# Causal mask moved from TensorE to VectorE, base and up products regrouped, and new instruction orders in a two-layer transformer kernel

**Profiler page.** The page is one execution under the profiler, slowest core; times in us unless marked ns, Lnnn a source line. Parts: engine busy times, 40 slices in busy tenths (PEclk is TensorE's granted clock), DMA queues, the critical chain, the costliest instruction groups (busy, mean ns, idle before and its releaser), DMA issues.

```text
span 693.7 us, 13382 instructions
## 1 busy us (share of the span) xinstructions
PE 647.0 (93%) x4432; PEld 574.0 (83%) x4432; DVE 581.3 (84%) x1892; ACT 434.3 (63%) x922; POOL 321.0 (46%) x857
## 2 busy tenths in 40 slices
PE   2677789999999999999999999999999999999994
PEld 2566669898989989898989989898989989887874
DVE  1575788898999989898998989898998989888672
ACT  2425475576857677676857677676857677565621
POOL 1335552464463545555454545555554535523311
PEclk9978999999999999999999999999999999999997
DMA  6000000001010000101010000101010000000001
GB/s 235 16 0 17 0 17 1 17 1 32 1 32 1 18 16 1 32 1 31 1 32 1 25 8 1 32 1 31 2 32 1 16 1 7 11 0 16 16 1 30
DMA packets 18692, 12.79 MB, mean 18 GB/s; under 512 B 704, under 2 KB 18240, under 8 KB 18368
## 3 DMA queue, kind: packets, MB, share of 16 engines
q1 hardware_dynamic: 18624, 11.95, 5.5%
HBM read 7.75 MB, written 4.19 MB: 17 GB/s over the span
## 4 chain that ended last, share of the span: by engine, by line
PE 84%; DVE 7%; ACT 4%; POOL 2%; issue 1%; DMA 1%; SPq 0%; ACTq 0%; POOLq 0%; DVEq 0%
PE bank L579 17%; PE bank L358 10%; PE bank L359 10%; PE bank L360 10%; PE bank L367 9%; PE bank L474 3%; PE bank L437 2%; PE bank L499 2%; PE bank L462 2%; PE bank L447 2%; PE bank L507 2%; PE bank L418 2%; PE bank L545 2%; PE bank L526 1%; PE bank L532 1%
## 5 line engine op out<-in xcount | busy, mean ns | idle before, releaser
L579 PE MATMUL bank<-whole,hid 128*128 128x128 f32 x1152 | 152.4, 276 | 0.3 <-DVE hid L1399 0.2
L579 PEld LDWEIGHTS bank<-whole,hid 128*128 128x128 f32 x1152 | 143.3, 192 | 5.5 <-issue 1.0
L940 ACT ACTIVATE silu<-bank 128x512 f32<-128x512 f32 x144 | 86.0, 597 | 77.9 <-PE bank L360 76.3
L358 PE MATMUL bank<-x3T_hi,w_hi 128*128 128x512 f32 x288 | 125.5, 436 | 0.5 <-POOL x3T_lo L1718 0.5
L359 PE MATMUL bank<-x3T_lo,w_hi 128*128 128x512 f32 x288 | 114.0, 396 | 0.0
L360 PE MATMUL bank<-x3T_hi,w_lo 128*128 128x512 f32 x288 | 113.7, 395 | 0.0
L1389 DVE TENSOR_TENSOR gu<-silu,bank 128x512 f32<-128x512 f32 x128 | 87.4, 682 | 16.2 <-PE bank L360 13.3
L1399 DVE TENSOR_TENSOR hid<-gu,bank 128x512 f32<-128x512 f32 x128 | 86.4, 675 | 2.7 <-PE bank L579 0.7
L1678 POOL TENSOR_TENSOR moment<-stats 128x4 f32<-128x4 f32 x192 | 33.7, 209 | 88.1 <-DVE stats L1200 58.6
L1664 POOL TENSOR_TENSOR qk<-rope_c,rope_s 128x512 f32<-128x512 f32 x32 | 41.5, 1306 | 63.6 <-DVE rope_s L1162 63.6
L1678 POOL TENSOR_TENSOR rstd<-moment,whole 128x4 f32<-128x4 f32 x64 | 65.3, 1020 | 5.0
(11 more groups left out here) (211 smaller groups left out, 1591.0 us busy)
## 6 DMA issues: line engine op xcount, KB each, us to landing
x_in<-x SPq DMA_DIRECT2D x16, 256.0 KB, 2.7
out<-x SPq DMA_DIRECT2D x16, 256.0 KB, 2.2
whole<-w_whole SPq DMA_DIRECT2D x1, 1198.5 KB, 5.7
w_raw<-w SPq DMA_DIRECT2D x1, 1152.0 KB
w_raw<-w SPq DMA_DIRECT2D x1, 546.0 KB, 6.8
whole<-w_whole SPq DMA_DIRECT2D x16, 32.0 KB
whole<-w_whole SPq DMA_DIRECT2D x1, 64.0 KB
```

The source lines that it names most:

```text
L358: mm(out, wh, mh, start=True, stop=False)
L579: last = mm(tile(YB, t), tile(hid[:, c % 2], t), whole[:, a:a + P], start=c == 0 and t == 0, stop=c == CHUNKS and t == TILES - 1)
L940: fn(silu[:, c % 2], GB[:], ACT.Silu).then_inc(a_silu.sem, 1)
```

**Starting point.**

| what | value |
|---|---|
| time, median of 3 runs (lowest to highest) | 695.49 us (695.19 to 696.72) |
| the profiled execution, and its span | 695.52 us, 693.7 us |
| busy, share of the span: TensorE, VectorE, ScalarE, GpSimd | 93%, 84%, 63%, 46% |
| chain that ended last, by engine | TensorE 84%, VectorE 7%, ScalarE 4% |
| expert down products (line 579), 1152 instructions | 152.4 us, 276 ns each |
| expert up products (lines 358 to 360), 3 x 288 instructions | 353.2 us, 436, 396 and 395 ns each |
| row maximum of the scores on VectorE (line 1329), 64 | 353 ns each |
| VectorE operations with two operands and a bank among them, 128 x 128 and 128 x 256 | 342 ns (line 1344), 476 ns (line 1193) |

**Reference program.**

```python
x = L0_attn_hidden_states                      # [32, 256, 128]
x = _layernorm(x + _L0_attn_ref(x, ...))       # linear attention with rotary q, k, a 5-tap convolution of v, gate, Wo
x = _layernorm(x + _L0_ffn_ref(x, ...))        # see below
x = _layernorm(x + _L1_attn_ref(x, W, b))      # see below
x = _layernorm(x + _L1_ffn_ref(x, ...))        # 16 routed experts (top 4) and a shared one, silu(x w1) * (x w3) @ w2

# _L0_ffn_ref: a base product and four low-rank ones, of which the router keeps one
base = jnp.einsum('bcd,od->bco', x, W)
l = jnp.stack([jnp.einsum('bcr,or->bco', jnp.einsum('bcd,rd->bcr', x, d), u) for d, u in zip(downs, ups)], axis=2)
return base + jnp.sum(ret[..., None] * l, axis=2)

# _L1_attn_ref: one head of causal attention
weights = jnp.einsum('btc,bTc->btT', q, k) * scale
logits = jnp.where(jnp.tril(jnp.ones((T, T))) == 0, -9.0e15, weights)
return jnp.einsum('btT,bTc->btc', jax.nn.softmax(logits, axis=-1), v)
```

**Modification.**

- `c_scores` drops its four bf16 products with the mask. VectorE reads the scores, forms the negative of their sum with the mask, and writes the result to SBUF (`neg_s`), with the row minimum taken in the same instruction; ScalarE's exponential then reads `neg_s` with a scale of -1.
- The four base products move into a piece of their own, `b_base`, and `b_up` keeps the four up products. The flag that clears the bank stands on the first base product alone, instead of on each tile's.
- The orders of the pieces on TensorE, ScalarE, VectorE and GpSimd are new, in the loop turn and in the first and last turns.

```diff
-        ident_b = sb("ident_b", [P, P], BF16)
-        causal_b = sb("causal_b", [P, P], BF16)
+        mask = sb("mask", [P, 3 * P])
+        neg_s = sb("neg_s", [P, SEQS, 3 * P])
...
-            def b_up(n):
-                pe.wait_ge(a_dnT.sem, a_dnT.at(n))
+            def b_base(n):
+                pe.wait_ge(a_xT[1].sem, a_xT[1].at(n))
                 if started(n):
                     pe.wait_ge(a_ez.sem, a_ez.at(n - 1))
                 for t in range(TILES):
-                    mm(tile(B1, t), tile(xT[1], t), raw("base"), start=True, stop=False)
-                    last = mm(tile(B1, t), tile(downT, t), up_x[:], start=False, stop=True)
+                    mm(tile(B1, t), tile(xT[1], t), raw("base"), start=t == 0, stop=False)
+
+            def b_up(n):
+                pe.wait_ge(a_dnT.sem, a_dnT.at(n))
+                for t in range(TILES):
+                    last = mm(tile(B1, t), tile(downT, t), up_x[:], start=False, stop=t == TILES - 1)
                 last.then_inc(p_up.sem, 1)
...
-                    mm(b[:, 0:P], ident_b[:], causal_b[:], start=True, stop=False)
-                    mm(b[:, 0:P], q0, k0, start=False, stop=True)
+                    mm(b[:, 0:P], q0, k0, start=True, stop=True)
                     mm(b[:, P:2 * P], q1, k0, start=True, stop=True)
-                    mm(b[:, 2 * P:3 * P], ident_b[:], causal_b[:], start=True, stop=False)
-                    mm(b[:, 2 * P:3 * P], q1, k1, start=False, stop=True).then_inc(p_s.sem, 1)
+                    mm(b[:, 2 * P:3 * P], q1, k1, start=True, stop=True).then_inc(p_s.sem, 1)
...
                 if d: d_hidden(i - 3, 1 - odd, 0)
                 if c: c_scores(i - 2)
+                if d: d_cT(i - 3)
                 if a: a_vT_(i)
-                if d: d_cT(i - 3)
                 if d: d_hidden(i - 3, 1 - odd, 1)
                 if c: c_pT(i - 2)
                 if a: a_qk(i)
                 if d: d_down(i - 3, 0)
                 if b: b_xT(i - 1)
                 if c: c_av(i - 2)
+                if a: a_g_(i)
+                if first_turn(i): fold_keys()
                 if a: a_v_(i)
                 if b: b_small(i - 1)
+                if a: a_qT_(i)
                 if d: d_hidden(i - 3, 1 - odd, 2)
-                if a: a_g_(i)
+                if a: a_kv(i)
                 if d: d_hidden(i - 3, 1 - odd, 3)
-                if a: a_qT_(i)
-                if a: a_kv(i)
+                if a: a_num_(i)
+                if d: d_down(i - 3, 1)
+                if c: r_xT(i - 2, odd)
                 if d: d_hidden(i - 3, 1 - odd, 4)
-                if d: d_down(i - 3, 1)
-                if a: a_num_(i)
+                if c: r_gate(i - 2)
                 if d: d_down(i - 3, 2)
-                if c: r_xT(i - 2, odd)
+                if b: b_base(i - 1)
+                if a: a_aT(i)
+                if d: d_down(i - 3, 3)
+                if b: b_dnT(i - 1)
                 if d: d_hidden(i - 3, 1 - odd, 5)
-                if c: r_gate(i - 2)
-                if b: b_dnT(i - 1)
-                if d: d_down(i - 3, 3)
-                if a: a_aT(i)
                 if b: b_up(i - 1)
                 if d: d_down(i - 3, 4)
-                if first_turn(i): fold_keys()
                 if d: d_hidden(i - 3, 1 - odd, 6)
...
-                        fn(prob[:, s, a:a + w], b[:, a:a + w], ACT.Exp, bias=neg_max[:, t:t + 1],
+                        fn(prob[:, s, a:a + w], neg_s[:, s, a:a + w], ACT.Exp, scale=-1.0, bias=neg_max[:, t:t + 1],
                            accum_out=row_sum[:, t:t + 1]).then_inc(a_exp.sem, 1)
...
-            nc.vector.tensor_copy(ident_b[:], ident).then_inc(setup_v.sem, 1)
-            nc.vector.tensor_copy(causal_b[:], const("causal")).then_inc(setup_v.sem, 1)
+            nc.vector.memset(mask[:, P:2 * P], 0.0).then_inc(setup_v.sem, 1)
+            nc.vector.tensor_copy(mask[:].rearrange("p (a d) -> p a d", d=P)[:, 0:3:2], const("causal").unsqueeze(1).broadcast_to([P, 2, P])).then_inc(setup_v.sem, 1)
...
                     for i, (a, w) in enumerate(((0, P), (P, 2 * P))):
-                        red(top_s[:, 2 * s + i:2 * s + i + 1], b[:, a:a + w], AX.X, ALU.max).then_inc(v_max.sem, 1)
+                        nc.vector.tensor_tensor_reduce(neg_s[:, s, a:a + w], b[:, a:a + w], mask[:, a:a + w], -1.0, LARGE,
+                                                       ALU.add, ALU.min, top_s[:, 2 * s + i:2 * s + i + 1]).then_inc(v_max.sem, 1)
...
-                    tt(top_l[:, pair], top_s[:, pair], row, ALU.add).then_inc(g_max.sem, 1)
+                    tt(top_l[:, pair], row, top_s[:, pair], ALU.subtract).then_inc(g_max.sem, 1)
```

More of the change, by code:

```diff
@@ L47 @@
 CVW = P + 1
+LARGE = 3.0e38
 LOGITS = PROJ + len(RANKS)
@@ L640, in first_turns @@
                 a_out(0)
+                fold_keys()
                 a_vT_(1)
@@ L645, in first_turns @@
                 a_g_(1)
+                b_base(0)
                 a_v_(1)
@@ L663, in first_turns @@
                 c_av(0)
+                a_g_(2)
+                b_xT(1)
+                b_small(1)
                 a_v_(2)
-                b_xT(1)
-                a_g_(2)
+                a_kv(2)
                 a_qT_(2)
-                b_small(1)
-                a_kv(2)
+                r_xT(0, 0)
                 a_num_(2)
-                r_xT(0, 0)
                 r_gate(0)
                 b_dnT(1)
+                b_base(1)
+                b_up(1)
                 a_aT(2)
-                b_up(1)
+                d_hidden(0, 0, 0)
+                d_hidden(0, 0, 1)
                 a_xT_(3, 1, 1)
-                d_hidden(0, 0, 0)
+                c_xT(1)
                 a_out(2)
[L679 to L682, removed]
+                c_value(1, 0)
                 c_project(1)
-                c_value(1, 0)
                 c_value(1, 1)
                 c_scores(1)
-                a_v_(3)
                 d_cT(0)
-                a_g_(3)
+                a_vT_(3)
+                d_down(0, 0)
                 c_pT(1)
-                b_xT(2)
+                d_down(0, 1)
                 c_av(1)
                 d_hidden(0, 0, 2)
-                d_down(0, 0)
-                a_kv(3)
+                a_qk(3)
+                b_xT(2)
+                d_hidden(0, 0, 3)
                 b_small(2)
-                d_hidden(0, 0, 3)
-                d_down(0, 1)
+                d_down(0, 2)
+                a_g_(3)
+                d_hidden(0, 0, 4)
+                a_v_(3)
+                r_xT(1, 1)
                 a_qT_(3)
[L700 to L703, removed]
                 d_down(0, 3)
                 r_gate(1)
+                a_kv(3)
+                d_hidden(0, 0, 5)
+                b_base(2)
                 b_dnT(2)
-                d_hidden(0, 0, 5)
-                a_aT(3)
+                a_num_(3)
                 b_up(2)
@@ L711, in first_turns @@
                 d_hidden(0, 0, 6)
-                a_out(3)
+                a_aT(3)
+                d_down(0, 5)
                 d_hidden(0, 0, 7)
-                d_down(0, 5)
+                d_down(0, 6)
                 d_hidden(0, 0, 8)
                 c_xT(2)
-                d_down(0, 6)
+                a_out(3)
+                c_value(2, 0)
                 c_project(2)
                 d_down(0, 7)
-                c_value(2, 0)
                 d_down(0, 8)
@@ L734, in last_turns @@
                 d_hidden(13, 1, 2)
+                d_hidden(13, 1, 3)
                 d_down(13, 1)
-                d_hidden(13, 1, 3)
                 d_down(13, 2)
+                r_xT(14, 0)
                 d_hidden(13, 1, 4)
-                r_xT(14, 0)
+                r_gate(14)
+                d_down(13, 3)
+                b_base(15)
+                b_dnT(15)
                 d_hidden(13, 1, 5)
-                r_gate(14)
+                b_up(15)
                 d_hidden(13, 1, 6)
-                d_down(13, 3)
-                b_dnT(15)
                 d_down(13, 4)
-                b_up(15)
                 d_hidden(13, 1, 7)
                 d_down(13, 5)
+                d_hidden(13, 1, 8)
                 d_down(13, 6)
-                d_hidden(13, 1, 8)
+                c_xT(15)
                 d_down(13, 7)
-                d_down(13, 8)
-                c_xT(15)
                 d_hidden(14, 0, 0)
                 c_project(15)
+                d_down(13, 8)
                 c_value(15, 0)
+                c_value(15, 1)
+                d_hidden(14, 0, 1)
                 d_cT(14)
-                d_hidden(14, 0, 1)
-                c_value(15, 1)
+                c_scores(15)
                 d_hidden(14, 0, 2)
-                c_scores(15)
-                d_down(14, 0)
                 c_pT(15)
                 c_av(15)
+                d_down(14, 0)
+                d_down(14, 1)
                 d_hidden(14, 0, 3)
-                d_down(14, 1)
                 d_hidden(14, 0, 4)
                 d_down(14, 2)
-                d_hidden(14, 0, 5)
```

(258 more changed lines are left out.)

28 lines of the change are left out of this document (13 added, 15 removed).

**Forecast.** TensorE was taken as the bound: 0.38 (mask) + 0.16 (base and up products) - 0.09 (type change) = 0.45 us a block, 7.2 us in all, plus 0.8 us for first and last blocks, gave 687.5 us, range 683.0 to 692.5.

**Effect.** About level: a run takes 0.42% less time than it did.

| | before | after |
|---|---|---|
| median of 6 runs each (lowest to highest) | 696.11 us (694.33 to 698.46) | 693.02 us (691.35 to 697.49) |
| profiled execution, its span, mean granted clock | 695.52 us, 693.7 us, 0.980 | 694.82 us, 693.0 us, 0.970 |

The ratio of the times is 0.9958, with a 95% interval of 0.9937 to 0.9978: the change is faster, by about 3 us (0.4%), where 8 were forecast. The profiled execution of after is the second slowest of its six runs, so its span shows less of the gain than the medians.

What follows compares the result with a forecast made beforehand.

Steps and rivals of the forecast that it cites:

- That TensorE bounds the steady part: Steady stretch: TensorE always busy at full clock, VectorE 92%, ScalarE 69%; shortening TensorE's stream shortens the run.
- The mask's removal at 0.38 us a block: Scores on TensorE: leaving out four mask products cuts 1.71 us to 1.29 to 1.33, about 0.38 us a block.
- A block's gain taken 16 times: Whole run: a gain of 0.45 us a block, counted for each of 16 blocks, 7.2 us in all.
- Four base and then four up products, said to save 0.16 us a block: Up stage on TensorE: 1.29 us alternating becomes 0.86 to 0.89 for base plus 0.24 for up products.
- A toll of 0.09 us for one more change from float32 to float32r products: TensorE outside the up stage: one more float32r entry after float32 work, paying 0.32 instead of 0.23 us.
- That the new orders cost nothing in the steady part: Steady blocks: the sum of 0.45 us a block held no wait from the new orders, as long as VectorE keeps up.
- a rival, in which VectorE becomes the bound: Much slower reduction or orders delaying VectorE: 0.9 us more a block, 702 us; chance of slower 0.07.
- That VectorE would hold the new reduction: VectorE's 353 ns reductions become 342 to 476 ns writing operations, some 0.2 us more a block, held by its idle 8%.
- Filling and draining, given as 0.8 us of gain: First three blocks and the last, not bound by TensorE: new orders may win or lose a microsecond or two; 0.8 us gain given.

**Why the prediction was wrong: the gain from the mask came, and a wait that a new order made took much of it.**

**The main cause of the measured time.** The change makes the kernel about 0.4% faster (ratio 0.9958, 0.9937 to 0.9978) because the mask's four products in each block leave TensorE, which bounds the steady stretch. With that part alone the kernel before ran at 0.994 (0.9922 to 0.9958), and a block took 38.52 us instead of 38.88. The gain stays at less than half of the 8 us that were forecast mainly because the new order on TensorE asks for the masked key-value matrix earlier than the new order on VectorE, with a convolution tap of 0.74 us ahead of the masking, delivers it. TensorE stands still for about 0.24 us in each turn until that matrix is there: the block takes 38.70 us. With the tap and the masking swapped on VectorE, and nothing else, it took 38.42 us, and the kernel ran at 0.9871 (0.985 to 0.9892).

**That TensorE bounds the steady part** and that its shorter stream shortens the run: right. Before, it was busy for all of 300 to 400 us at the full granted clock (1.00, the 2.4 GHz level).

**The mask's removal at 0.38 us a block:** right in kind, and near the 0.36 us that it took off the block alone, but the nearness is in part luck. The four products cost 0.45 us like for like: in the new orders the scores took 1.79 us with them and 1.34 without. In the old order, ahead of a float32r product, they took 1.71 us with the mask products; six score products ahead of such a product took 1.26 us in the changed kernel's last turns, which again makes 0.45. With the mask alone removed they took 1.36 us, since the next product seems to wait 0.10 us for an input from GpSimd; no run tested that wait.

**A block's gain taken 16 times:** too often. TensorE bounds the 12 turns of the loop, and not the filling and the draining: 12 x 0.36 = 4.3 us for the mask alone agrees with the 4.2 us that its median gained (697.14 to 692.93).

**Four base and then four up products, said to save 0.16 us a block:** wrong, a mis-sized term. They took 1.29 us alternating, 0.82 + 0.47 in a row in the same place, and 0.90 + 0.40 in the changed kernel. The grouping alone measured 1.0004 (0.999 to 1.0018), and its block was 0.04 us shorter. The prediction took an up product of 128 columns for a quarter of a 512-column one, 0.06 us. It costs 0.40 / 4 = 0.10 us. The Trainium skill, "TensorE: Matmul & The Clock Gate", section "LDWEIGHTS (loading the stationary operand)", makes a weight load last by the number of its columns; for 128 columns an estimate by its formula is 107 ns, near the 0.10 us step here. The trace gives such a load 192 ns, but loads overlap the products, so the step from start to start is the cost that counts. In these traces each product has a weight load of its own (64 loads for 64 up products), which would explain why a narrow product costs nearly as much as one of 256 columns (0.12 us) and why eight float32 instructions of 16 columns took 0.85 us, nearly as long as eight of 128; no run tested that by itself. The same page, section "Back-to-back issue gap", says that the spacing of such pairs is set by both operations; its 131 ns for 512 columns is not what this kernel shows, where they are 0.23 us apart, and the measurement decides.

**A toll of 0.09 us for one more change from float32 to float32r products:** wrong. The first float32r product is indeed followed after 0.32 instead of 0.23 us, but the float32 group before it is shorter by as much: behind an expert's hidden products, four down products (eight instructions) took 0.80 or 0.81 us ahead of a float32r product and 0.89 us ahead of a float32 one. So no time is lost at the boundary. The base and up products agree: alternating, with eight changes between the types, and sorted, with two, they took 1.29 us.

**That the new orders cost nothing in the steady part:** the step that failed. The prediction counted instructions on TensorE and never asked of each piece whether its input would be there at the new place. It named late deliveries only as a rival, in which VectorE becomes the bound and the time rises to 702 us; VectorE did not become the bound, and one late delivery of 0.24 us a turn was enough. The diff had the answer: the loop turn of TensorE loses the group of down products that stood between an expert's hidden products and the products with `kv_m`, the masked key-value matrix, while VectorE's turn does `conv_tap(i, 1)` and then `a_kv(i)`. In the kernel before, the matrix was ready 1.64 us before TensorE asked for it. With the mask back on TensorE and the new orders kept, the kernel was slower than before, at 1.0052 (1.003 to 1.0074) and 39.2 us a block; so the orders and the grouping together cost 0.33 us a block, and the gap of 0.24 us was the same with less work on VectorE. Its load is not the cause, its order is.

The parts of the steady block are not independent. With the orders and the grouping first it went from 38.88 to 39.21 us (+0.33), and then with the mask off TensorE to 38.70 (-0.51). With the mask first it went to 38.52 (-0.36), and then with the rest to 38.70 (+0.18). The removal of the mask is worth 0.15 us more under the new orders; 0.10 of that fits the wait just named, as another piece stands there between the scores and the product that seemed to wait. Against the sum of the forecast: the mask was worth 0.45 and not 0.38 us, the grouping at most 0.04 and not 0.16, the change of type cost nothing and not 0.09, and the wait, put at nothing, cost the 0.28 us that the swap took back. That makes 0.21 us, where 0.18 were measured.

**That VectorE would hold the new reduction:** right. The fused instruction took 355 ns on average where the plain maximum took 353, and each is followed by a second one that reads out the accumulator, 83 ns. The Trainium skill, "VectorE: DVE Perf Modes", section "Two Vector instructions with no wait between them", says that an operation with an accumulator output is two instructions; the trace agrees, with 64 of each. VectorE was busy for 92.35 of 100 us after and 92.31 before.

**Filling and draining, given as 0.8 us of gain:** not borne out. In the draining the new order costs: from the last key projection to TensorE's last group it is 51.73 us, against 50.62 before and 50.45 with the mask alone, and only 0.68 us of that were won just ahead of it. A place where time is lost shows as a wait (TensorE's timeline of the changed kernel):

```profile
636.25 0.39 PE L361 MATMUL bank<-x3T_hi,w_lo 128*128 128x512 f32 x1
637.28 0.50 PE L359 MATMUL bank<-x3T_hi,w_hi 128*128 128x512 f32 x1 [0.64 <-DVE gu L1398]
```

The expert's next product waits there for VectorE's `gu`. The filling differs between executions by more than the orders can be seen to do. Up to the fourth key projection it took 168.26 us in the kernel before and 169.68 with the mask alone, which has the same first orders; and three kernels with the new first orders needed 31.41, 31.51 and 33.51 us (the changed kernel's profiled execution) from the first key projection to the second. How much of it is due to the new first turns stays open. No run has the first or the last turns alone.

**What to carry to other kernels.**

Where one engine is full, removing instructions from it is worth what its timeline shows between starts, here 0.36 of 0.45 us, as long as no other wait takes its place. A new order has to be costed piece by piece on both sides of each semaphore: for every piece that moved, compare when the other engine delivers with when this one now asks. In a full stream of short pieces a wait of 0.24 us a turn is easily missed among the waits, as it is filed under "issue"; the distance of a landmark from turn to turn shows it at once.

**What the runs showed of the hardware.**

- A product with its own weights costs 0.10 us at 128 columns in float32r (0.40 us for four), 0.12 at 256, and 0.23 at 512: below 256 columns the cost hardly falls with the width. For float32 instructions, eight of 16 columns took 0.85 us (308.50 to 309.35 in the changed kernel) and eight of 128 took 0.80 to 0.90.
- The mean granted clock of whole executions varied between 0.969 and 0.984. In the six profiled ones it was 1.00 from 170 to 680 us, so what was lost was lost in the filling and at the very end. The slowest execution had the lowest clock: the changed kernel took 691.35, 693.0 and 693.05 us at 0.979 and 697.49 at 0.969. In the profiled execution of after TensorE ran at a granted clock of 0.50, the 1.2 GHz level, from 32 to 40 us, after a stretch in which it was busy for 1.87 of 4 us (24 to 28 us) and 2.31 of 4 us (28 to 32 us); the execution of before shows 0.76 from 36 to 40 us and 0.50 from 40 to 44. Single executions can't tell a difference of 2 us in such a kernel, while the distance between landmarks repeats to 0.05 us or better.
